# The gate with four products a tile instead of six, in a fused attention and expert block

### What does this kernel compute?

```python
xn = _layernorm(x)
# attention: Q, K, V = xn @ W.T + b; Q, K = elu(.) + 1; KV = sum over tokens of K V
#            out = (Q KV) / (Q . sum K + 1e-6), then @ Wo.T + bo
scores = jnp.einsum('ntd,de->nte', xn, gate_w)      # 8 experts: the gate
probs = jax.nn.softmax(scores, axis=-1)
g, m = jax.lax.top_k(transpose(probs, (0, 2, 1)), 256)   # each expert picks 256 tokens of a batch
h = jax.nn.gelu(xn[m] @ w1) @ w2                    # 256 -> 1024 -> 256
moe = scatter_add(g * h)
return x + attention(xn) + moe
```

### What was edited?

The gate's high and low weights lie side by side, so that a product of a high token part with both of them is one matmul with 16 columns; the low token part is multiplied with the 8 high columns alone. A tile then has four products. The 16 columns are added in pairs by a VectorE reduction from PSUM to SBUF (`logits`), which releases the bank; maximum and difference read SBUF. In ScalarE's loop the four weight passes of a batch, which stood at the end of steps 1, 4, 5 and 7, now stand at the end of step 5, before the query work of steps 6 and 7, and at the end of step 7.

```diff
-            wg = sb("wg", [P, 2, DC, E], F16)
+            wg = sb("wg", [P, DC, 2, E], F16)
...
+            logits = sb("logits", [P, 2, HALF, E], F32)
...
-            gsub_done = event("gsub_done", per=2, credit=1)
+            logits_done = event("logits_done", per=2, credit=1)
+            gsub_done = event("gsub_done", per=2)
...
+                    scan = SCAN0 <= n < PIECE_NB + SCAN0
...
                         if j == 1 and s2:
                             blocks_out(m)
+                        if scan and j in (6, 7):
+                            piece(n, j - 5)
                         if j in (2, 3):
                             queries(n, j - 2)
...
                         if j in (6, 7):
                             queries(n, j - 4)
-                        if SCAN0 <= n < PIECE_NB + SCAN0 and j in (1, 4, 5, 7):
-                            piece(n, (1, 4, 5, 7).index(j))
+                        if scan and j == 5:
+                            piece(n, 0)
+                        if scan and j == 7:
+                            piece(n, 3)
...
                 def gate_max(n, h):
                     dve.wait_ge(gated, at(gated, n, h))
-                    v.tensor_reduce(gmax[:, h, :], pG[:, h, :, 0:E], AX.X, ALU.max).then_inc(gmax_done, 1)
+                    v.tensor_reduce(logits[:, h, :, :], pG[:, h, :, 0:2 * E].rearrange("p j (b e) -> p j e b", b=2),
+                                    AX.X, ALU.add).then_inc(logits_done, 1)
+                    dve.wait_ge(logits_done, at(logits_done, n, h))
+                    v.tensor_reduce(gmax[:, h, :], logits[:, h, :, :], AX.X, ALU.max).then_inc(gmax_done, 1)
                     dve.wait_ge(gmax_done, at(gmax_done, n, h))
-                    v.tensor_tensor(gsub[:, h, :, :], pG[:, h, :, 0:E],
+                    v.tensor_tensor(gsub[:, h, :, :], logits[:, h, :, :],
                                                  gmax[:, h, :].unsqueeze(2).to_broadcast([P, HALF, E]), ALU.subtract).then_inc(gsub_done, 1)
...
                 def gate(n, j):
                     h, jj = divmod(j, HALF)
                     cols = slice(jj * P, (jj + 1) * P)
-                    terms = [(0, 0), (0, 1), (1, 0)]
                     if n == 0 and j == 0:
                         pe.wait_ge(wlow, at(wlow, 0, 2))
                     if jj == 0:
-                        pe.wait_ge(gsub_done, at(gsub_done, n, h - 1))
-                    for k, (a, b) in enumerate(terms):
+                        pe.wait_ge(logits_done, at(logits_done, n, h - 1))
+                    for a in range(2):
                         for c in range(DC):
-                            last = t.matmul(pG[:, h, jj, 0:E], xT[h][:, a, c, cols], wg[:, b, c, :],
-                                            start=k == 0 and c == 0, stop=k == 2 and c == DC - 1)
+                            wide = (2 - a) * E
+                            last = t.matmul(pG[:, h, jj, 0:wide], xT[h][:, a, c, cols], wg[:, c, 0:2 - a, :].rearrange("p b e -> p (b e)"),
+                                            start=a == 0 and c == 0, stop=a == 1 and c == DC - 1, skip_group_check=True)
```

More of the change, by code:

```diff
@@ L683, in _ @@
                 for ev in (*row_out, *mix_out, *piece_done, xm_done, veps_done, rstd_done, *x_turned, kv_done, k_done, kv_used,
-                           kv_out, gsub_done, q_proj, qraw_done, q_done, shifted, den, kv_turned, qz_done, mix_done,
+                           kv_out, logits_done, q_proj, qraw_done, q_done, shifted, den, kv_turned, qz_done, mix_done,
                            gel_done, hlo_done, y_mm, y_done, wlo_done, *fin_out):
@@ L785, in weights_high @@
                         a.activation(dst, src[:, :].rearrange("p (c e) -> p c e", c=DC), ACT.Copy, scale=wsc[:, col:col + 1]).then_inc(whi, 1)
-                    a.activation(wg[:, 0, :, :], graw[:, :, :], ACT.Copy, scale=wsc[:, 1:2]).then_inc(whi, 1)
+                    a.activation(wg[:, :, 0, :], graw[:, :, :], ACT.Copy, scale=wsc[:, 1:2]).then_inc(whi, 1)
                     act.wait_ge(wturn, at(wturn, 0, 3))
@@ L978, in weight_rest @@
                     src, s, hi, lo = ((pP[1], 2, wkv[:, 0, :, 0:D], wkv[:, 1, :, 0:D]), (pQ, 2, wkv[:, 0, :, D:2 * D], wkv[:, 1, :, D:2 * D]),
-                                      (pO, 0, wq[:, 0, :, :], wq[:, 1, :, :]), (None, 1, wg[:, 0, :, :], wg[:, 1, :, :]))[i]
+                                      (pO, 0, wq[:, 0, :, :], wq[:, 1, :, :]), (None, 1, wg[:, :, 0, :], wg[:, :, 1, :]))[i]
                     full = graw[:, :, :] if src is None else src[:, :].rearrange("p (c e) -> p c e", c=DC)
@@ L1434, in _ @@
                 reciprocals(m, 0, True)
-                pe.wait_ge(gsub_done, at(gsub_done, NB - 1, 1))
+                pe.wait_ge(logits_done, at(logits_done, NB - 1, 1))
                 pe.wait_ge(qraw_done, at(qraw_done, NB - 1, 3))
```

### What does the profiler show before the change?

How to read it: one execution, slowest core, us unless ns; L and a number is a source line. 1 busy time by engine, 2 the same in 40 slices (tenths; PEclk the granted TensorE clock), 3 DMA queues, 4 the chain that set the end, 5 groups by cost and what they waited for, 6 DMA issues and landing times.

```text
span 1901.6 us, 39471 instructions
## 1 busy us (share of the span) xinstructions
PE 1868.1 (98%) x13818; PEld 1275.2 (67%) x13818; DVE 1278.4 (67%) x2579; ACT 1270.6 (67%) x2045; POOL 1030.7 (54%) x947
## 2 busy tenths in 40 slices
PE   6999999999999999999999999999999999999998
PEld 4566666666676666666666666666666666666666
DVE  6677888888757777755787875555555555555556
ACT  6988887767746666666666666666666666666665
POOL 5656566666445554554455555545554555555453
PEclk9999999999999999999999999999999999999999
DMA  6888788879665655665667667576766666676857
GB/s 176 230 221 245 212 252 233 232 231 249 196 184 131 129 120 121 147 178 147 168 151 186 153 160 178 133 183 152 190 154 158 169 140 183 155 187 154 183 120 222
DMA packets 448901, 338.24 MB, mean 178 GB/s; under 512 B 224757, under 2 KB 430330, under 8 KB 448762
## 3 DMA queue, kind: packets, MB, share of 16 engines
q1 hardware_dynamic: 383674, 253.84, 48.1%
q0 software_dynamic: 48864, 66.88, 19.4%
q10 hardware_dynamic: 16224, 15.73, 2.5%
HBM read 185.61 MB, written 100.40 MB: 150 GB/s over the span
## 4 chain that ended last, share of the span: by engine, by line
PE 70%; DMA 1%; DVE 0%; issue 0%; ACT 0%; POOL 0%; SPq 0%; POOLq 0%
PE pY L1951 35%; PE pH L1936 35%; DMA lacc<-acc 1%; DMA acc<-yo,idx 0%; POOL acc L1710 0%; PE pR L295 0%; ACT lffn L1746 0%; DVE yo L1812 0%; PE pN L235 0%; PE pN L279 0%; DVE lmix L1861 0%; DVE fffn L1858 0%; ACT hid L1735 0%; DVE hid L1796 0%; ACT gel L1732 0%
## 5 line engine op out<-in xcount | busy, mean ns | idle before, releaser
L1951 PE MATMUL pY<-w2s,hid 128*128 128x256 f16 x6144 | 756.6, 273 | 0.8 <-DVE hid L1796 0.8
L1936 PE MATMUL pH<-xgT,w1s 128*128 128x512 f16 (+1 forms) x3120 | 747.7, 376 | 1.3 <-PEq L324 1.3
L1951 PEld LDWEIGHTS pY<-w2s,hid 128*128 128x128 f16 x6144 | 599.7, 98 | 180.7 <-DVE yo L1812 3.6
L1710 POOL DMA_INDIRECT acc<-yo,idx x254 | 407.0, 1602 | 521.4 <-DVE yo L1812 448.4
L1796 DVE SCALAR_TENSOR_TENSOR hid<-gel,cur,hid 128x512 f16<-128x512 f32 (+1 forms) x520 | 384.7, 740 | 445.5 <-ACT hid L1735 437.0
L1732 ACT ACTIVATE gel<-pH,cur 128x512 f32<-128x512 f32 (+1 forms) x520 | 353.7, 680 | 476.9 <-PE pH L1936 456.3
L1936 PEld LDWEIGHTS pH<-xgT,w1s 128*128 128x128 f16 x3120 | 305.2, 98 | 252.4 <-DMA xgT<-xg 1.6
L1735 ACT ACTIVATE hid<-gel,cur 128x512 f16<-128x512 f32 (+1 forms) x520 | 372.1, 715 | 16.8
L219 POOL DMA_INDIRECT xg<-table,idx x256 | 286.7, 1120 | 112.1 <-issue 58.2
L1260 PE MATMUL pP<-wkv,xT 128*128 128x512 f16 x768 | 201.7, 381 | 5.8 <-DVE bias_rows L974 4.7
L722 POOL TENSOR_SCALAR xm<-xring,moments 128x256 f32<-128x256 f32 x128 | 128.1, 1010 | 71.1 <-DVE xhl L995 71.0
(11 more groups left out here) (235 smaller groups left out, 1887.6 us busy)
## 6 DMA issues: line engine op xcount, KB each, us to landing
stage<-in_w SPq DMA_DIRECT2D x160, 512.0 KB, 6.4
xring<-in_x SPq DMA_DIRECT2D x16, 1024.0 KB, 6.0
x2ring<-in_x SPq DMA_DIRECT2D x16, 1024.0 KB, 6.9
table<-xhl SPq DMA_DIRECT2D x32, 512.0 KB, 4.0
mix<-x2ring SPq DMA_DIRECT2D x32, 512.0 KB, 3.3
acc<-zeros SPq DMA_DIRECT2D x16, 1024.0 KB, 4.7
fmix<-mix SPq DMA_DIRECT2D x48, 256.0 KB, 2.9
facc<-acc SPq DMA_DIRECT2D x48, 256.0 KB, 3.8
```

The source lines that it names most:

```text
L1710: g.indirect_dma_start(acc, bass.IndirectOffsetOnAxis(ap=idx[q][:, s:s + 1], axis=0), yo[i][:, s, :], None, compute_op=ALU.add).then_inc(a ...
L1936: last = t.matmul(pH[hc % 4][:, tok], w[:, aw, c, hc * P:(hc + 1) * P], xgT[i][:, ad, c, tok], start=k == 0 and c == 0, stop=k == 2 and c ...
L1951: last = t.matmul(pY[s // 2][:, s % 2, :], hid[:, hc % 4, ad, s * P:(s + 1) * P], w[:, aw, hc, :], start=hc == 0 and k == 0 and s % 2 == 0 ...
```

### What were the times without the change?

| | before |
|---|---|
| median of 3 runs | 1903.57 us (1902.72 to 1904.08) |
| profiled execution | 1903.31 us, its span 1901.6 us |
| TensorE busy | 1868.1 us (98%) |
| VectorE busy | 1278.4 us (67%) |
| ScalarE busy | 1270.6 us (67%) |
| GpSimd busy | 1030.7 us (54%) |
| granted TensorE clock | 0.998 |

### What was expected?

The prediction took TensorE to set the pace in the first stage, where the gate lies. It summed 6.6 + 1, less about half a microsecond, to a gain near 7 us: 1896.5 us, between 1893.0 and 1901.0.

### Did it help?

The kernel needs nearly the same time, 0.18% less.

| | before | after |
|---|---|---|
| median of 19 runs each | 1904.14 us (1902.23 to 1905.89) | 1900.61 us (1898.62 to 1903.92) |
| ratio | | 0.9982, 95% interval 0.9976 to 0.9989 |
| profiled execution, span | 1903.31 us, 1901.6 us | 1900.01 us, 1898.3 us |

The kernel became 3.5 us faster, half of the 7 us that were forecast.

A forecast was written before the change was run, and what follows sets the result against it.

The forecast's parts named there:

- The products: Gate on TensorE: 16-column products keep the 26 ns pitch, so two fewer in each of 128 tiles save 6.6 us.
- VectorE's later results: 32 new sums on VectorE, about 0.25 us each, 8 us in all, cost about half a microsecond through later results.
- ScalarE's weight passes: Passes only change places in ScalarE's loop; may give back up to 1 us of TensorE's 5.4 us idle there.
- The gate bank's earlier release: Gate bank released by the sum, not the subtraction; 5.3 us of waiting weight loads should shrink by 1 to 2 us.
- The strongest way to the other side: Passes and longer VectorE chain delay query and mix results over 0.6 us at 16 batch ends; near 1907 us; slower: 0.05.

### Why the forecast of 7 us was twice the gain

The main cause: in the middle of a batch TensorE needs two divisions from VectorE, and the sum that the change adds stands ahead of them in VectorE's queue. In the steady batches it takes back 0.30 of the 0.40 us that the missing products save in a batch (batch times here are from one batch's first bias product on TensorE to the next one's). With the sum left out and all else changed, the kernel took 1896.96 us instead of 1900.61, which is the missing half. The 3.5 us that were measured came from ScalarE's passes: the passes moved alone, with the old gate, took 1900.08 us against 1903.72 before (ratio 0.9983), and the new gate alone 1903.88 (ratio 1.0000). By the medians, in us: the passes gave 3.6, the products 3.1, and the sum took 3.65; the forecast had up to 1, 6.6 and half of one.

**The products, forecast 6.6 us: right in the pitch and in the batch, not borne out in the whole time.** The step was that a product with 16 columns takes the same 26 ns of TensorE's time as one with 8, so that 256 products fewer save 256 x 26 ns. Eight products take 0.21 us after the change, twelve took 0.31. The Trainium skill, in "TensorE: Matmul & The Clock Gate", section "Wait — 56ns, not 53.3ns?", states that the distance from one matmul's start to the next never falls below about 25 ns, however few the columns; the trace agrees, with 26 ns on average at 8 columns alone and at 8 and 16 mixed. With the sum left out, the batch takes 31.44 us against 31.84 with the old gate and the passes moved: 0.40 us, where 16 x 26 ns = 0.42 were forecast. Batches 3 to 14 give 5.5 us together (378.9 against 384.4). In the whole time these two kernels lie only 3.1 us apart (1896.96 and 1900.08 us). Part of the saving is thus lost elsewhere: the traced execution without the sum was the fastest of five and shows no loss, but with the sum kept and the maximum and difference put later, where batches 3 to 14 also take 378.9 us, the trace has batches 0 to 2 end 4.1 us later (106.0 against 101.9 us).

**VectorE's later results, forecast at half a microsecond in all: the step that failed.** The prediction put the 32 sums on an engine "with a sixth of its time free", and so all but off the path. The busy share of a stage says nothing of a place in the queue. In the middle of each batch VectorE takes the query feature from ScalarE, the gate's maximum and difference, from batch 5 on a search for the largest probabilities (0.68 us), the key feature and then the divisions, and TensorE's output product needs the second of these. In batch 12 of the changed kernel the sum moved the key feature back by 0.26 us, this took 0.52 us instead of 0.40, and the first division stood 4.00 us behind the bias product of tile 4 (counted from zero) instead of 3.61 in the kernel before. Without the sum TensorE would have had 0.16 us to spare there. With it, it waited 0.22 us, and its second output product followed the first after 0.29 us instead of 0.21, together 0.30.

Traced, this step grew by 2.6 us in batches 5 to 13, by 0.8 in batch 2 and by 1.1 in batch 15, against the kernel without the sum: 4.5 us from a term of half a microsecond, and 3.65 us by the medians. In batches 3 and 4, where the search is not yet in the queue, and in batch 14 it did not grow; batch 2 has no search either, but there the query feature came 0.77 us later than in batch 3. (Batches 3 to 14 as a whole take 382.3 and 378.9 us; the 0.8 us of this that is not the hold-up lies in batch 14, where TensorE waited 1.03 us for the transposing DMA.) That it is the place is shown by the kernel that keeps the sum and puts the maximum and the difference behind the divisions: again 378.9 us for these batches, and 1897.31 us in all (ratio 0.9969). The search is longer than the sum and stands in the same row; no run moved it.

**ScalarE's weight passes, forecast "up to 1 us": mis-sized, with 3.6 us measured.** It was argued that ScalarE has 37 of 250 us idle in the stage. The old place at the end of step 1 stood ahead of the query work of steps 2 and 3, and thus at the head of the same row: in batch 5 the query feature started 2.26 us behind tile 4's bias product before, and 1.61 us with the passes moved alone. Batches with passes fell from 32.36 to 31.84 us by that alone, the time of those without. With passes in the old place and the new gate, these batches take 32.57 us. The larger gain here hid the failed step: that 1900.61 us still lies inside the stated range, near its upper end of 1901.0, is luck.

**The gate bank's earlier release, forecast 1 to 2 us:** the prediction's sum of 6.6 + 1 less half a microsecond holds one microsecond for this and the passes together, and does not say for which. The wait for the bank fell by 2.5 us, from 5.3 to 2.8. Of this 2.0 us lay behind the first 100 us of the span, and they vanished with the passes moved alone as well; the earlier release itself is left with about 0.6 us, in the first batches. There TensorE then met a wait for the transposing DMA (1.62 us in batch 1, none at that point before). Batches 0 to 2 ended at 101.0 to 101.9 us in the three traces without a sum, before among them, and at 102.8 to 106.0 us in the five with one. One execution of each kernel was traced, the untraced ones of the kernel without the sum were up to 4.9 us slower than its traced one, and what delays the transposes was not tried: whether the sum has a part in it stays open.

**The strongest way to the other side** that the prediction named was a hold-up by longer VectorE and ScalarE work at the batch ends, and 1907 us. The hold-up was real, but it lay in the middle of the batch, and at 0.30 us it stayed under what the products save. Three more reductions in the same place made it 0.97 us a batch and 1907.26 us.

### What carries over to other kernels?

When work moves from a saturated engine to one with time to spare, look up in the timeline what stands behind it in that engine's queue, and how much slack the saturated engine has at the point where it needs that: here TensorE had 0.16 us to spare at one point of a batch and the sum set that point back by 0.39 us, while the stage's busy share said that a sixth of VectorE was free. If a new operation has to stand in such a row, move what is needed later (here maximum and difference) behind the operation that is waited for. Where a change has two parts, time them apart; the part that looked like housekeeping, moving four passes, gave as much alone as the whole change.

### What was not expected of the hardware?

**The gate's difference became seven times as long.** The difference of the second half of a batch, 128 x 32, took 0.19 us as long as it read PSUM. In the changed kernel it reads two tiles in SBUF, and in 13 batches it took 1.31 us. Each time an addition on GpSimd (`x2ring`, 128 x 512) started together with it, and the difference ended 0.05 us behind the addition's end. First the kernel before in batch 12, then the changed kernel:

```profile
420.83 0.19 DVE L1004 TENSOR_TENSOR gsub<-pG,gmax 128x32 f32<-128x32 f32 x1
```

```profile
418.28 1.31 DVE L1014 TENSOR_TENSOR gsub<-logits,gmax 128x32 f32<-128x32 f32 x1
418.28 1.27 POOL L752 TENSOR_TENSOR x2ring<-x2ring,rows_all 128x512 f32<-128x512 f32 x1
```

All 32 differences together took 15.2 us longer than before, most of the 22 us by which VectorE became busier. The 13 long ones held nothing up in the steady batches: the kernel that puts the first half's maximum and difference behind the divisions has the 13 long differences too, and the same batch time of 31.44 us as the kernel without the sum, which has none.

**An added VectorE operation can cost nothing** in the place where the one before it cost 0.39 us: with one more reduction the start of the key feature moved by 0.12 us, and its length went from 0.52 back to 0.40, so that the divisions did not move. GpSimd's subtraction (`xm`) ran beside it. In the kernel without the sum the subtraction took 1.31 us where the key feature (0.40 us) fell into it, and 0.92 us just before; in the changed kernel both were longer, 1.15 and 0.52 us.

```profile
399.98 1.31 POOL L723 TENSOR_SCALAR xm<-xring,moments 128x256 f32<-128x256 f32 x1
```

```profile
404.23 1.15 POOL L724 TENSOR_SCALAR xm<-xring,moments 128x256 f32<-128x256 f32 x1
```

The Trainium skill, in "SBUF — State Buffer", section "Who interferes with whom", states that a VectorE instruction with two SBUF inputs contends with a GpSimd instruction that reads SBUF, and that the port pair they share is an exclusive lock. The difference that ends with GpSimd's addition agrees with that, and so does the 0.39 us that the subtraction gained without the sum, which is the key feature's length. That both were longer in the changed kernel is not explained by it alone. Neither is batch 12 of the kernel with one more reduction, where the key feature began 0.59 us into a subtraction and neither was longer (0.40 and 0.92 us); in most other batches of that kernel the subtraction took 1.15 us. No run here took GpSimd's work away.
